# Two SAGE convolutions gathered directly and kept feature-major, and graph-convolution logits left in PSUM

## The diff under test

Both SAGE convolutions get functions of their own, `sage1_phase` and `sage2_phase`, in place of `conv_phase`. They gather windows straight into SBUF by the tables, with the windows as the stationary side of the product, so that the sums come out feature-major; all products, with 512 columns each, are feature-major too, and PE turns only the result into rows. The input is loaded feature-major from a second copy that the host lays out. The weights of the one-hot matrices (column 2 of the table) hold one over the count of edges. The tables are made ahead of the convolutions, their loads and the conversion are spread over the first convolution, and the whole input (75,008 rows of 512 B, 38.4 MB) is copied into the gathered table by ScalarE's queue from the start of the program. The step tables of `conv_phase` go. The big table store is written with its two inner dimensions joined. The second graph convolution also stores its result scaled once more (`zs`), and the third adds that tile to the PSUM sum by a product with the identity; the logits stay in one of six PSUM buffers, where the maximum, the exponential and the residual read them.

```diff
+        @block.scalar
+        def _(act):
+            half = NODES // 2
+            act.dma_start(C.big[0:B1, :], A.x[0:B1, :]).then_inc(C.copied, 16)
+            for n in range(2):
+                act.dma_start(C.big[B1 + n * half:B1 + (n + 1) * half, :], A.x[n * half:(n + 1) * half, :]).then_inc(C.copied, 16)
...
-            sp.wait_ge(quant_ready, 1)
-            sp.dma_start(C.bounce[:, :], quant_sb[:, :]).then_inc(bounced, 16)
-            sp.wait_ge(bounced, 16)
-            sp.dma_start(row[:, :, :], C.bounce[:, :].rearrange("(o q) s -> o q s", o=1)).then_inc(row_in, 16)
...
-            L(V.tensor_scalar(sel2[:, :], C.iota[0:TILES, 0:STEPS], endc[:, :], None, ALU.is_lt))
-            L(V.tensor_copy(bc[:, 0, :], quant[:, 1:2].to_broadcast([TILES, P])))
-            L(V.tensor_copy(bc[:, 1, :], quant[:, 0:1].to_broadcast([TILES, P])))
-            L(V.scalar_tensor_tensor(sel[:, :], C.iota[0:TILES, 0:STEPS], quant[:, 1:2], sel2[:, :],
-                                     ALU.is_ge, ALU.mult))
-            dve.sem_inc(sel_ready, 1)
...
-            sp.dma_start(C.emeta[0:EDGES, :].rearrange("(p j) c -> p j c", j=EB), rows[:, :, :]).then_inc(stored, 16)
+            sp.dma_start(C.emeta[0:EDGES, :].rearrange("(p j) c -> p (j c)", j=EB), rows[:, :, :].rearrange("p j c -> p (j c)"))\
+                .then_inc(stored, 16)
...
+def load_windows(nc, C, eng, t, arrived):
+    starts = nc.values_load_multi_w_load_instructions(
+        C.ptr[0:1, NB * t:NB * (t + 1)], engines=(eng.engine,), min_val=0, max_val=EROWS + P * (OV - 1))[1]
+    for b in range(NB):
+        eng.dma_start(C.wmeta[:, NB * t + b, :], C.emeta[ds(starts[b], P), :]).then_inc(arrived, 16)
...
+def sage1_phase(nc, C, A):
+    NT = TILES
+    WR, XR, OHR, HR, RR = 4, 4, 3, 3, 3
+    PARTS = [(0, 2), (2, 6), (6, 14)] + [(s, s + 7) for s in range(14, NT, 7)]
+    AHEAD = 12
...
+        win = sb("win", [P, WR, NB, D])
+        xT = sb("xT", [P, XR, TILE])
+        oh = sb("oh", [P, OHR, NB, P])
+        aT = sb("aT", [P, 2, TILE])
+        hT = sb("hT", [P, HR, TILE])
+        hrow = sb("hrow", [P, RR, NB, D])
+        back = sb("back", [P, NB * 8], I32)
+        pagg = [ps("pagg_" + "ab"[q], [P, TILE]) for q in range(2)]
+        pH = [ps("phid_" + "ab"[q], [P, TILE]) for q in range(2)]
+        pR = [ps("prow_" + "ab"[q], [P, NB, D]) for q in range(2)]
+        pover = ps("pover", [P, D])
+        gathered = C.gathered["sage1"]
...
+        over = Overflow(nc, C, "sage1", sb, sem, pover[:, :], D, C.big[0:B2, :], B1, 0, 2)
+        block = ctx.enter_context(nc.Block())
+        @block.sync
+        def _(sp):
...
+            load_windows(nc, C, sp, 0, meta_in[0])
+            nodes(0)
+            nodes(1)
+            sp.wait_ge(C.copied, 16 * C.n_copies)
+            over.sync(sp)
+            for t in range(2, 2 + AHEAD, 2):
+                load_windows(nc, C, sp, t, meta_in[part_of[t]])
+            for t in range(2, NT + 5):
+                if t + AHEAD < NT:
+                    load_windows(nc, C, sp, t + AHEAD, meta_in[part_of[t + AHEAD]])
+                if t < NT:
+                    nodes(t)
+                if 4 <= t < NT + 4:
+                    store_features(t - 4)
+                if t >= 5:
+                    store_rows(t - 5)
...
+        @block.gpsimd
+        def _(pool):
+            pool.wait_ge(C.copied, 16 * C.n_copies)
+            over.pool(pool)
+            for t in range(NT):
+                k = t % WR
+                if t == PARTS[part_of[t]][0]:
+                    pool.wait_ge(idx_made, part_of[t] + 1)
+                if t >= WR:
+                    pool.wait_ge(agg_done, t - WR + 1)
+                for b in range(NB):
+                    at = NB * t + b
+                    pool.indirect_dma_start(
+                        out=win[:, k, b, :], out_offset=None, in_=C.big[0:B2, :],
+                        in_offset=bass.IndirectOffsetOnAxis(ap=C.idx[:, 0, at:at + 1], axis=0)).then_inc(gathered[k], 16)
+        @block.tensor
+        def _(pe):
+            T = nc.tensor
+            over.tensor(pe)
+            def sums(t):
+                q, k = t % 2, t % WR
+                pe.wait_ge(oh_ready, t + 1)
+                pe.wait_ge(gathered[k], 16 * NB * (t // WR + 1))
+                if t >= 2:
+                    pe.wait_ge(aT_ready, t - 1)
+                for b in range(NB):
+                    mm = T.matmul(pagg[q][:, b * P:(b + 1) * P], win[:, k, b, :], oh[:, t % OHR, b, :], start=True, stop=True)
+                mm.then_inc(agg_done, 1)
+            def hidden(t):
+                q = t % 2
+                pe.wait_ge(x_in[t % XR], 16 * (t // XR + 1))
+                if t >= 2:
+                    pe.wait_ge(hT_ready, t - 1)
+                T.matmul(pH[q][:, :], C.w1r[:, :], xT[:, t % XR, :], start=True, stop=False)
+                pe.wait_ge(aT_ready, t + 1)
+                T.matmul(pH[q][:, :], C.w1l[:, :], aT[:, q, :], start=False, stop=True).then_inc(hid_ps, 1)
...
+            sums(0)
+            for t in range(NT + 1):
+                if t + 1 < NT:
+                    sums(t + 1)
+                if t < NT:
+                    hidden(t)
+                if t >= 1:
+                    turn(t - 1)
+        @block.scalar
+        def _(act):
+            S = nc.scalar
+            for t in range(1, 2 + AHEAD, 2):
+                load_windows(nc, C, act, t, meta_in[part_of[t]])
+            def read(t):
+                q = t % 2
+                act.wait_ge(agg_done, t + 1)
+                if t >= 2:
+                    act.wait_ge(hid_ps, t - 1)
+                S.activation(aT[:, q, :], pagg[q][:, :], ACT.Copy).then_inc(aT_ready, 1)
+            def relu(t):
+                k = t % HR
+                act.wait_ge(hid_ps, t + 1)
+                if t >= HR:
+                    act.wait_ge(hT_out[k], 16 * (t // HR))
+                    act.wait_ge(row_ps, t - HR + 1)
+                S.activation(hT[:, k, :], pH[t % 2][:, :], ACT.Relu, bias=C.b1l[:, :]).then_inc(hT_ready, 1)
+            read(0)
+            for t in range(NT):
+                if t + 1 < NT:
+                    read(t + 1)
+                relu(t)
+        @block.vector
+        def _(dve):
+            V = nc.vector
+            c = Chain(dve, chain_made, 10)
+            def convert(n):
+                s, e = PARTS[n]
+                at = slice(NB * s, NB * e)
+                tmp = back[:, 0:NB * (e - s)]
+                dve.wait_ge(meta_in[n], 16 * NB * (e - s))
+                c.begin(n)
+                c.link(V.tensor_tensor(C.wrel[:, at, 1], C.wrel[:, at, 1], C.wbase[:, at], ALU.subtract))
+                for m, base in enumerate((B1, B2, B3 // 2)):
+                    c.link(V.tensor_scalar(tmp, C.wmeta[:, at, 0], -2.0, -1.0 - base, ALU.mult, ALU.add))
+                    c.link(V.scalar_tensor_tensor(tmp, C.wmeta[:, at, 0], 0.0, tmp, ALU.is_lt, ALU.mult))
+                    c.link(V.scalar_tensor_tensor(C.idx[:, m, at], C.wmeta[:, at, 0], float(base), tmp, ALU.add, ALU.add))
+                    if m == 0:
+                        dve.sem_inc(idx_made, 1)
+            def onehot(t):
+                if t >= OHR:
+                    dve.wait_ge(agg_done, t - OHR + 1)
+                one_hot(nc, C, oh[:, t % OHR, :, :], t, 2).then_inc(oh_ready, 1)
...
+            convert(0)
+            over.vector(dve)
+            convert(1)
+            onehot(0)
+            onehot(1)
+            onehot(2)
+            convert(2)
+            for t in range(NT + 1):
+                if t >= 1:
+                    rows(t - 1)
+                if t + 3 < NT:
+                    onehot(t + 3)
+                for n in range(3, len(PARTS)):
+                    if t == PARTS[n][0] - 6:
+                        convert(n)
...
+def sage2_phase(nc, C, A):
+    NT = TILES
+    WR, XR, HR, OHR, YR = 4, 4, 4, 3, 3
...
+        pagg = [ps("pagg_" + "ab"[q], [P, TILE]) for q in range(2)]
+        pZ = [ps("psum_" + "ab"[q], [P, TILE]) for q in range(2)]
+        pR = [ps("prow_" + "abc"[q], [P, NB, D]) for q in range(3)]
+        pover = ps("pover", [P, D])
...
+        over = Overflow(nc, C, "sage2", sb, sem, pover[:, :], D, C.big[0:B3, :], B2, 0, 2)
+        block = ctx.enter_context(nc.Block())
+        @block.sync
+        def _(sp):
...
+            nodes(0)
+            nodes(1)
+            over.sync(sp)
+            for t in range(2, NT + 6):
+                if t < NT:
+                    nodes(t)
+                if t >= 6:
+                    store(t - 6)
...
+        @block.gpsimd
+        def _(pool):
+            over.pool(pool)
+            gather_windows(nc, C, pool, gathered, C.big[0:B3, :], C.idx[:, 1, :], win, WR, agg_done)
+        @block.tensor
+        def _(pe):
+            T = nc.tensor
+            over.tensor(pe)
...
+            def product(t):
+                q = t % 2
+                pe.wait_ge(h_in[t % HR], 16 * (t // HR + 1))
+                if t >= 2:
```

(199 more changed lines are left out.)

864 lines of the change are left out of this document (156 added, 708 removed).

## What the kernel has to compute

```python
def sage_conv(x, src, dst, W_l, b_l, W_r, n_nodes):
    msg = x[src]
    agg = jax.ops.segment_sum(msg, dst, num_segments=n_nodes)
    cnt = jax.ops.segment_sum(jnp.ones((src.shape[0],), x.dtype), dst, num_segments=n_nodes)
    mean = agg / jnp.maximum(cnt, 1.0)[:, None]
    return mean @ W_l.T + b_l + x @ W_r.T
...
h = jax.nn.relu(sage_conv(x, src, dst, W1_l, b1_l, W1_r, n))      # layer 0
out = sage_conv(h, src, dst, W2_l, b2_l, W2_r, n)
...                                                               # layer 1: attention over edges, FFN
def conv(h, W, b):                                                # layer 2: three graph convolutions
    h = h @ W
    msg = h[rowf] * norm[:, None]
    return jax.ops.segment_sum(msg, colf, num_segments=n) + b
h = jax.nn.relu(bn_eval(conv(x, W0, b0), g0, be0))
h = jax.nn.relu(bn_eval(conv(h, W1, b1), g1, be1))
return jax.nn.log_softmax(conv(h, Wl, bl), axis=1)
...                                                               # layer 3: mean over neighbours, linear, relu
x = _layernorm(x + _L0_gnn_ref(...)); x = _layernorm(x + _L1_gnn_ref(...))
x = _layernorm(x + _L2_gnn_ref(...)); x = _layernorm(x + _L3_gnn_ref(...))
```

## Baseline

| | |
|---|---|
| time, median of three runs | 5,867.99 us (5,862.74 to 5,874.48) |
| profiled execution | 5,860.85 us, span 5,859.2 us |
| PE busy (matmuls) | 4,529.5 us, 77% |
| VectorE busy | 3,309.6 us, 56% |
| ScalarE busy | 2,218.4 us, 38% |
| GpSimd busy | 2,678.2 us, 46% |
| mean granted clock of PE | 0.841 |

### Profiler output for the unedited kernel

One profiled execution on the slowest core, in us unless ns is written; L12 is line 12 of the kernel. 1 busy time (PEld: TensorE's weight loads), 2 busy tenths in 40 slices (PEclk: granted clock), 3 DMA queues, 4 the chain that ended last, 5 costly groups with the idle time before them and its releaser, 6 DMA issues. The chain is left out here.

```text
span 5859.2 us, 90989 instructions
## 1 busy us (share of the span) xinstructions
PE 4529.5 (77%) x21932; PEld 3279.1 (56%) x21932; DVE 3309.6 (56%) x10756; ACT 2218.4 (38%) x5226; POOL 2678.2 (46%) x2931
## 2 busy tenths in 40 slices
PE   2888858888629894998999998999799844444776
PEld 2666646667415552655444446777688833333665
DVE  4444426666602227999455553333366679996666
ACT  0222214444201112333555554555322246664444
POOL 2553026510037761222222226555477766664776
PEclk9889978898857776999999998999899955555667
DMA  2666437765392225555444444555588856664555
GB/s 55 173 173 155 116 110 212 217 174 153 110 124 57 57 50 168 166 163 152 128 145 144 145 131 144 161 163 162 149 263 262 263 153 173 174 175 120 157 158 150
DMA packets 1326295, 894.15 MB, mean 153 GB/s; under 512 B 175268, under 2 KB 1246024, under 8 KB 1325699
## 3 DMA queue, kind: packets, MB, share of 16 engines
q1 hardware_dynamic: 1132564, 632.09, 39.2%
q0 software_dynamic: 88848, 206.30, 12.9%
q10 hardware_dynamic: 104544, 51.92, 3.2%
HBM read 591.33 MB, written 311.29 MB: 154 GB/s over the span
## 5 line engine op out<-in xcount | busy, mean ns | idle before, releaser
L1632 POOL DMA_INDIRECT ga_win<-scratch_big,c_idx x392 | 372.0, 949 | 245.7 <-issue 96.4
L1632 POOL DMA_INDIRECT gc_win<-scratch_big,c_idx x392 | 374.4, 955 | 202.2 <-issue 97.9
L1632 POOL DMA_INDIRECT gb_win<-scratch_big,c_idx x392 | 372.3, 950 | 125.2 <-issue 112.1
L1632 POOL DMA_INDIRECT po_win<-scratch_big,c_idx x392 | 371.7, 948 | 124.3 <-issue 113.4
L913 DVE SCALAR_TENSOR_TENSOR sage_acc<-sage_acc,c_keep,sage_pagg 128x520 f32<-128x520 f32 (+1 forms) x200 | 150.3, 751 | 416.4 <-PE sage_pagg L1056 383.0
L2067 PE MATMUL ga_prow<-c_wg,ga_h1T 128*128 128x256 f32 x1568 | 354.6, 379 | 1.8 <-ACT ga_outb L2108 1.7
L2981 POOL TENSOR_TENSOR ff_small<-ff_small,ff_half_pow 128x4 f32<-128x4 f32 x98 | 98.7, 1007 | 540.2 <-DVE ff_small L2949 540.2
L2067 PEld LDWEIGHTS ga_prow<-c_wg,ga_h1T 128*128 128x128 f32 x1568 | 297.8, 190 | 84.3 <-issue 48.8
L1056 PE MATMUL sage_pagg<-sage_win,sage_onehot 128*128 128x130 f32 (+1 forms) x1600 | 249.8, 306 | 120.8 <-DMA sage_win<-scratch_msg 63.2
L1809 POOL TENSOR_TENSOR at_sumT<-at_outT,at_xT 128x512 f32<-128x512 f32 x98 | 125.5, 1280 | 460.4 <-ACT at_outT L1879 460.4
L1056 PEld LDWEIGHTS sage_pagg<-sage_win,sage_onehot 128*128 128x128 f32 x1600 | 231.4, 222 | 127.4 <-issue 70.8
(11 more groups left out here) (538 smaller groups left out, 12592.6 us busy)
## 6 DMA issues: line engine op xcount, KB each, us to landing
sage_tile<-in_x SPq DMA_DIRECT2D x204, 256.0 KB, 3.5
scratch_big<-ga_outb SPq DMA_DIRECT2D x98, 512.0 KB, 3.5
gb_rin<-scratch_big SPq DMA_DIRECT2D x98, 512.0 KB, 4.8
at_win<-scratch_msga SPq DMA_DIRECT2D x392, 68.5 KB, 1.9
sage_win<-scratch_msgx SPq DMA_DIRECT2D x408, 65.5 KB
sage_win<-scratch_msg SPq DMA_DIRECT2D x408, 64.0 KB
sage_tile<-scratch_h SPq DMA_DIRECT2D x102, 256.0 KB, 3.3
scratch_h<-sage_outb ACTq DMA_DIRECT2D x99, 256.0 KB, 2.4
```

The source lines that it names most:

```text
L1632: pool.indirect_dma_start(out=win[:, k, b, :], out_offset=None, in_=table, in_offset=bass.IndirectOffsetOnAxis(ap=idx[:, at:at + 1], axis= ...
```

## A guess before measuring

It took gathers to bound both SAGE convolutions and the third graph convolution. Edge stage starting earlier (minus 441 us), its own saving (minus 30), third (minus 84) and second graph convolution (plus 15) gave minus 540: 5,330 us, range 5,230 to 5,460.

## On the chip

The kernel now needs 8.3% less time.

The changed kernel takes 5,379.8 us (median of four runs, 5,372.4 to 5,389.4), against 5,868.3 us before: 0.9168 of it, 95% interval 0.9148 to 0.9188, or 488.5 us less. The profiled execution took 5,373.7 us, its span is 5,371.9 us.

A forecast was written before the change was run, and what follows sets the result against it.

The forecast's parts named there:

- the pace of the gathers: Both SAGE convolutions: 392 windows gathered into SBUF, a gather issued every 1.25 us, 490 us in all, 520 us a stage.
- the extra 35 us for VectorE's layer statistics: Second SAGE convolution: some 35 us on top of 520 us, as VectorE has layer statistics beside the one-hots.
- The rival path of the forecast: Both SAGE convolutions: PE stays at half its clock, about 650 us each, 5,560 us in all; no separate chance given.
- the first gather near 150 us: Setup and tables, 184 us before: lose a 44.6 us table store and small operations; with contention, first gather near 150 us.
- The rate of the copy: Start of the program: the new 38.4 MB input copy runs at 289 GB/s and takes about 133 us.
- The third graph convolution was forecast to lose 84 us: Third graph convolution: 392 VectorE additions (135 us) go; from 629 us to the gathers' pace, about 545 us, minus 84 us.
- The second graph convolution was forecast to gain 15 us: Second graph convolution: one more product and 25.7 MB of stores make it longer, plus 15 us.
- a forecast 30: Edge stage: no longer waits for its own copy, nor converts the tables, minus 30 us.
- The strongest path to a slower kernel: Both SAGE convolutions: DMA contention holds gathers at 2 us each, about 5,900 us; slower overall had chance 0.02.

## Review

### Why the prediction was right in its total, and where it was off

The forecast was 5,330 us, in a range of 5,230 to 5,460 us; measured were 5,379.8 us, 488.5 us less than before where 540 us were forecast.

**The main cause.** 400 of the 488 us came from the two SAGE convolutions (1,480.5 to 1,080.5 us), and 98.6 us from the third graph convolution. The convolutions lost their way of messages through DRAM, with its order of steps; now a tile of 512 nodes goes through at GpSimd's pace of four direct gathers, 5.0 us, in the second, and at SyncE's turn of 5.5 us in the first. The old convolutions were bound each by another part. The first went at PE's serial order around one output buffer in PSUM: with three such buffers and the same work it took 663.6 and not 739.7 us, and without its bias products (90 us of PE) it took 78 us less. Both of these runs stopped near 663 us, where VectorE waited some 250 us for SyncE's window loads; what the remaining 100 us down to 560.1 us are due to was not taken apart. The second took 741 us and moved by neither (745 and 746 us); its PE waited for the loads that SyncE issued for each step, and when the bias products (93 us) were left out, these waits rose by 92 us, from 95 to 187 us. SyncE's issues of the node tile stayed 6.8 to 6.9 us apart in all three. The Trainium skill, page "Perfetto Trace Analysis", section "Matmuls", says that independent groups of products should rotate through different PSUM banks, so that one is emptied while the next runs; the first convolution agrees, with 76 us from that alone, and the second gained nothing by it.

**What sets the pace now was told right for one of the two.** The forecast put both convolutions at the pace of the gathers, 1.25 us each, 520 us a stage and 35 us more for the second. The second took 520.4 us, and with one gather of four left out it fell by 104 us, so it is bound by GpSimd's gathers; the extra 35 us for VectorE's layer statistics were wrong, as VectorE was busy for only 349 us there. The first took 560.1 us: one turn of SyncE's queue, with the table loads moved into it and the reading of their addresses, is 5.5 us in the median, and not the 5.0 us of four gathers; with one gather of four left out the stage lost only 12 us. The forecast had no term for this queue. With half of these loads on ScalarE's queue the stage took 520.8 us and the kernel 5,338.4 us. The sum of the two stages, 1,075 us forecast and 1,080.5 us measured, was right by luck: the two errors cancelled. The page "DMA: Bandwidth & Descriptors" of the Trainium skill says in the section on issuing engines that several issuing engines only save issue time, usually small beside the transfer; here many small transfers made it 41 us of the kernel.

**The gain does not rest on the shorter PE work.** PE's busy time in the two stages fell from 1,147 to 733 us, about as much as the stages themselves, which looks like a cause. With four transposes and four bias products a tile put back into the changed kernel, PE was busy for 990 us and the kernel took only 9.5 us more. In the old order it was otherwise: there the first convolution gave back 78 of 90 us of PE work. The last 157 us of old PE work were not tried; the old 559 and 588 us of PE are above the 490 us that the gathers take in a stage, so some of it would have shown. The rival path of the forecast, a PE at half its clock that binds both stages near 650 us, did not come: the granted clock was 0.88 and 0.92, most of the time at the upper of its two levels (2.4 GHz is 1.0, 1.2 GHz is 0.5).

**The step that failed: the first gather near 150 us.** It came at 222.6 us. The rate of the copy was judged well (133 us forecast; it was done near 123 us), but the small loads of setup and the tables were taken to run beside it with little contention. In the changed kernel a load of 0.5 KB that was issued at 5 us landed 116.7 us later, SyncE's issues take 13 to 22 us each during the copy, where the first nine took 0.4 to 0.7 us, and VectorE stands for 101.5 us. Setup took 149 us and not 84 us, and the tables stood behind the copy rather than beside it. These 73 us are more than the whole miss of the sum (minus 487 us between the spans, where minus 540 us was forecast); the graph convolutions gave 25 us of it back. The convolutions (5.5 us) and the edge stage (7 us) add to the miss, and 7.5 us are one of counting: the forecast took the old edge stage from its start at 1,666 us, its first gather stands at 1,673.5 us. Setup's loads alone ahead of the copy are not the lever: with the copy held back until they had landed, the next loads waited, 75.6 us, and the kernel took 5,371.7 us. Whether the table stage's five loads ahead of it would help was not tried.

**The smaller terms.** The third graph convolution was forecast to lose 84 us and lost 98.6 us: VectorE's busy time fell from 570 to 454 us, and the stage now goes with the gathers, 490 us from the first to the last. This part was read from the two traces, between barriers, and not undone in a run of its own; whether six PSUM buffers in place of three had a share is open. The second graph convolution was forecast to gain 15 us for one more product on VectorE and 25.7 MB of stores, and gained 4.7 us, although its DMA share rose from 0.83 to 0.95. The edge stage lost 23 us of a forecast 30. The strongest path to a slower kernel, gathers held at 2 us by contention, did not come: they took 0.944 us in the median in both convolutions, at DMA shares of 0.67 and 0.68. Its price was also misread. The 15 gathers in 30 us beside the old copy were issued 1.26 us apart, 0.95 us each, and then GpSimd stood once for 12.8 us for PE, which had waited 38 us for gathered rows to land: beside a copy it was the landing that was slow and not the gather's issue.

```profile
1703.36 0.95 POOL L1436 DMA_INDIRECT es_gx<-scratch_big,es_gdst  x1 [0.30 <-issue]
1717.12 0.95 POOL L1436 DMA_INDIRECT es_gx<-scratch_big,es_gsrc  x1 [12.81 <-PE es_pxd L1456]
```

That SyncE's turn set the pace of the old second convolution was read from its waits and from two runs in which it did not move; no run lifted SyncE's loads from it, so this is not shown by an experiment.

### What to carry to other kernels

When a stage is rebuilt, ask for each of its queues what one turn takes, the issuing queue with its register loads too: here the gathers gave 5.0 us a tile and SyncE's turn 5.5 us, and moving half of its small loads to an idle queue was worth 41 us. A fall of an engine's busy time that equals the gain is no proof; put the work back and measure. And a bulk copy that fills the DMA engines is not free beside stages of small dependent loads: here VectorE waited 101.5 us in setup, and 75.6 us in the table stage when the copy came later.

### What the runs showed of the hardware that I had not expected

A copy within DRAM, of 38.4 MB in packets of 8 KB (4,784 packets, 38.46 MB), ran at 322 GB/s between 5.6 and 123 us with a DMA share of 0.99, and stretched another queue's issue of a small load from 0.49 us to 20 us, after nine issues that it left alone. GpSimd's issue of gathers beside the smaller copy of the kernel before was not stretched (0.95 us each, 1.26 us apart); their landing was, and PE waited 38 us for it.

PE's granted clock (a mean between 1.2 GHz, 0.5, and 2.4 GHz, 1.0) rose in the two new convolutions when PE had more work: with products added it was 0.93 and 0.96 in place of 0.88 and 0.92, and 257 us of added busy time cost the kernel 9.5 us. In the old first convolution it rose without more work: three output buffers raised it from 0.91 to 0.95, and the same products took 540 us of PE's busy time in place of 559 us; with the bias products left out, and PE busy for 410 of 662 us, it was 0.97. In the old second, leaving them out lowered it from 0.86 to 0.83.
